# Row totals on another engine, another ranking of the instruction orders, and a shorter head

### Which function is being tuned?

```python
x = x + attn(layernorm(x))
x = x + ffn(layernorm(x))
# attn: q = rms_norm(x @ Wq) * gq, k = rms_norm(x @ Wk) * gk, v = x @ Wv, per head of 128 columns
#       softmax(causal(q @ k.T * 128 ** -0.5)) @ v, then @ Wo
# ffn:  (silu((x @ gate_w.T) * gate_s) * ((x @ up_w.T) * up_s)) @ down_w.T * down_s
```

### What was edited?

Four edits. The row total moves from GpSimd to ScalarE, in one step for a beat with one slot of keys, in two (`part`, `total`) for a beat with two slots. Ranks are no longer a small number per kind of step but the beat that a step belongs to less a lead (`AHEAD`). The model of the plan no longer lets steps that are listed in `PORT` on VectorE and GpSimd run at the same time; the chip is not told of it, only the order comes from it. The first normalization of the rows is spread: chunk 0 goes first, chunks 1 to 3 are due at beats 0, 12 and 28.5, each in its own buffer, the weights of the output projection and the feed-forward block come later. Some costs of the plan change too.

```diff
+PORT = {"dve": ("lo", "w_lo", "row_lo", "row_lo2", "norm", "norm2", "ff_lo", "ff_lo16", "gains"),
+        "pool": ("hi", "k_gain", "k_lo")}
+AHEAD = dict(score=7, max=2, exp=-4, bias=3, part=0.5, total=8, inverse=1, hi=-7, lo=-1.5, turn=0.5, q=10,
+             q_squares=3.5, q_hi=14, q_lo=10, q_scale=19, turn_q=14.5, pv=-15.5, out_hi=-4, out_lo=4.5, wo=5, x_add=-8)
+ROWS_DUE = (-100, 0, 12, 28.5)
+FF_DUE = (4, 14, 22)
+WEIGHTS_AHEAD = 48
+KV_AHEAD = 0
+NORM2_AFTER = 16.5
+OF_HEAD = ("score", "max", "exp", "bias", "part", "total", "inverse", "hi", "lo", "turn")
...
+def uses_port(step, engine):
+    return step[0] in PORT.get(engine, ())
+def place_of(step):
+    b = step[1] if step[0] in OF_HEAD else GH * step[1]
+    return b - AHEAD[step[0]]
...
+        self.rank[step] = place_of(step) if rank is None else rank
...
         def opens(step):
+            if uses_port(step, self.engine[step]):
+                return max(start_at[step], port_free - 0.12)
...
+            if uses_port(step, name):
+                port_free = clock[name]
...
-        add("sp", ("load_x", c), 0.6, (-9, -7, -6, -5)[c], lag=(5.8, 7.2, 8.8, 9.5)[c])
-        add("dve", ("stats", c), 1.7, 0, [("load_x", c)])
...
+        due = ROWS_DUE[c]
+        add("sp", ("load_x", c), 0.6, (-200, -190, -170, -150)[c], lag=(5.8, 7.2, 8.8, 9.5)[c])
+        add("dve", ("stats", c), 1.7, due, [("load_x", c), late("stats", c, 1), (None, ("w_lo", 0, W_Q), ("row_lo", 1), ("row_lo", 2))[c]])
...
-            add("pool", ("total", b), 0.29 if len(slots) == 1 else 0.67, 0, [("exp", b, len(slots) - 1), late("inverse", b, SMALL), late("total", b, 1)])
+            if len(slots) == 2:
+                add("act", ("part", b), 0.2, None, [("exp", b, 0), late("inverse", b, SMALL)], 0.2)
+            add("act", ("total", b), 0.2, None, [("exp", b, len(slots) - 1), late("inverse", b, SMALL), late("total", b, 1),
+                                                 ("part", b) if len(slots) == 2 else None], 0.2)
...
-                    if final:
-                        nc.gpsimd.tensor_scalar(total[:, a:a + 1], sums[:, a, 0:1], sums[:, a, 1:2], 2.0 ** -14,
-                                                ALU.add, ALU.mult).then_inc(total_done, 1)
-                    else:
-                        nc.gpsimd.tensor_scalar(total[:, a:a + 1], sums[:, a, 0:1], 2.0 ** -14, 1.0,
-                                                ALU.mult, ALU.mult).then_inc(total_done, 1)
...
+                elif kind == "part":
...
+                    act.wait_ge(pair_free[bank], count)
+                    nc.scalar.activation(part_sum[:, a:a + 1], sums[:, a, 0:1], ACT.Copy, scale=2.0 ** -14).then_inc(part_ready, 1)
+                elif kind == "total":
...
+                    if final:
+                        act.wait_ge(part_ready, parts_done(b + 1))
+                        nc.scalar.activation(total[:, a:a + 1], sums[:, a, 1:2], ACT.Identity, bias=part_sum[:, a:a + 1],
+                                             scale=2.0 ** -14).then_inc(total_done, 1)
+                    else:
+                        nc.scalar.activation(total[:, a:a + 1], sums[:, a, 0:1], ACT.Copy, scale=2.0 ** -14).then_inc(total_done, 1)
```

More of the change, by code:

```diff
@@ L74, in slots_done, with parts_done @@
     return sum(GH * len(score_slots(v)) for v in range(u)) + h * len(score_slots(u))
+def parts_done(b):
+    return sum(1 for c in range(b) if len(score_slots(c // GH)) == 2)
 def heads_at_once(u):
@@ L128, in add @@
     def add(self, engine, step, cost, rank, after=(), lag=None):
-        self.engine[step], self.cost[step], self.rank[step], self.lag[step] = engine, cost, rank, LAG[engine] if lag is None else lag
+        self.engine[step], self.cost[step], self.lag[step] = engine, cost, LAG[engine] if lag is None else lag
+        self.rank[step] = place_of(step) if rank is None else rank
         self.after[step] = [s for s in after if s is not None]
@@ L219, in make_plan @@
-    for g in range(GROUPS):
[L220 to L231, removed]
+        due = ROWS_DUE[c]
@@ new lines, in make_plan @@
+        add("sp", ("load_x", c), 0.6, (-200, -190, -170, -150)[c], lag=(5.8, 7.2, 8.8, 9.5)[c])
+        add("dve", ("stats", c), 1.7, due, [("load_x", c), late("stats", c, 1), (None, ("w_lo", 0, W_Q), ("row_lo", 1), ("row_lo", 2))[c]])
+        add("pool", ("root", c), 1.3, due, [("stats", c), late("root", c, 1)])
+        add("dve", ("norm", c), 1.35, due - 2, [("root", c), late("norm", c, 1)])
+        add("act", ("row_hi", c), 1.0, due, [("norm", c), late("row_hi", c, 1)])
+        add("dve", ("row_lo", c), 1.2, due - 2, [("row_hi", c), late("row_lo", c, 1)])
@@ new lines, in make_plan @@
+        add("sp", ("turn_rows", c), turned(16), due - 1, [("row_lo", c), late("turn_rows", c, 1)], 2.2)
+    add("dve", ("gains",), 1.4, -90, [("w_lo", 0, W_KV)])
+    for g in range(GROUPS):
+        for part, cost in ((W_KV, 0.75), (W_Q, 1.1), (W_O, 1.1)):
+            if g:
+                free = ("row_lo", NCH - 1) if (g, part) == (1, W_KV) else ("w_lo", g - (part == W_KV), (part - 1) % 3)
+                clear = (("kv", NCH * g - 1), ("q", NT * g - 1), ("wo", NT * g - 1))[part]
+                due = GH * NT * g - WEIGHTS_AHEAD + part
+            else:
+                free, clear, due = None, None, (-99, -97, -16)[part]
+            add("sp", ("load_w", g, part), 1.0, due if g else (-195, -180, -160)[part], [free], 4.0 + ((3.0, 5.0, 6.0)[part] if g == 0 else 0))
+            add("dve", ("w_max", g, part), cost + 0.35, due, [("load_w", g, part), ("v_lo", 0) if (g, part) == (0, W_O) else None])
+            add("pe", ("w_turn", g, part), 0.15, due - 3, [("w_max", g, part)])
+            add("dve", ("w_one", g, part), 0.45, due - 2, [("w_turn", g, part)])
+            add("pe", ("w_spread", g, part), 0.1, due - 3, [("w_one", g, part)])
+            add("dve", ("w_all", g, part), 0.15, due - 2, [("w_spread", g, part)])
+            add("dve", ("w_scale", g, part), 0.5, due - 1, [("w_all", g, part)])
+            add("act", ("w_hi", g, part), cost + 0.1, due, [("w_scale", g, part), clear])
+            add("dve", ("w_lo", g, part), cost + 0.1, due, [("w_hi", g, part)])
@@ L263, in make_plan @@
                 before = ("score", b, s - 1) if s else ("score", b - 1, len(score_slots((b - 1) // GH)) - 1) if b else None
-                add("pe", ("score", b, s), 0.00127 * w + (0.06 if s == len(slots) - 1 else 0.0), 1,
+                add("pe", ("score", b, s), 0.00127 * w + (0.06 if s == len(slots) - 1 else 0.0), None,
                     [before, ("turn_q", u), ("turn_k", NCH * g + (a + w - 1) // CHUNK)])
-                add("dve", ("max", b, s), 0.06 + 0.00104 * w, 0, [("score", b, s)])
@@ L267, in make_plan @@
-                add("act", ("exp", b, s), 0.235 + 0.000835 * w, 1,
+                add("dve", ("max", b, s), 0.06 + 0.00104 * w, None, [("score", b, s)])
+                add("act", ("exp", b, s), 0.235 + 0.000835 * w, None,
                     [("bias", b), ("lo", E_SPOT[b][1]) if E_SPOT[b][1] is not None else None, late("inverse", b, SMALL),
-                     ("exp", b, s - 1) if s else ("exp", b - 1, len(score_slots((b - 1) // GH)) - 1) if b else None])
-            add("dve", ("bias", b), 0.09 if len(slots) == 1 else 0.15, -1, [("max", b, s) for s in range(len(slots))] + [("q_scale", u)])
@@ L271, in make_plan @@
-            add("pool", ("total", b), 0.29 if len(slots) == 1 else 0.67, 0, [("exp", b, len(slots) - 1), late("inverse", b, SMALL), late("total", b, 1)])
-            add("dve", ("inverse", b), 0.08, 0, [("total", b), late("lo", b, SMALL), late("inverse", b, 1)])
+                     ("exp", b, s - 1) if s else ("exp", b - 1, len(score_slots((b - 1) // GH)) - 1) if b else None], 0.28)
+            add("dve", ("bias", b), 0.09 if len(slots) == 1 else 0.15, None, [("max", b, s) for s in range(len(slots))] + [("q_scale", u)])
@@ L273, in make_plan @@
+            if len(slots) == 2:
+                add("act", ("part", b), 0.2, None, [("exp", b, 0), late("inverse", b, SMALL)], 0.2)
+            add("act", ("total", b), 0.2, None, [("exp", b, len(slots) - 1), late("inverse", b, SMALL), late("total", b, 1),
+                                                 ("part", b) if len(slots) == 2 else None], 0.2)
+            add("dve", ("inverse", b), 0.08, None, [("total", b), late("lo", b, SMALL), late("inverse", b, 1)])
             gone = P_SPOT[b][1]
@@ L274, in make_plan @@
             m = heads_at_once(u)
-            add("pool", ("hi", b), 0.24 + 0.1075 * n, 1, [("inverse", b), late("hi", b, 1),
+            add("pool", ("hi", b), 0.24 + 0.1075 * n, None, [("inverse", b), late("hi", b, 1),
                                                           ("turn", last_of_turn(gone)) if gone is not None else None])
-            add("dve", ("lo", b), 0.115 + 0.134 * n, 2, [("hi", b), late("lo", b, 1)])
+            add("dve", ("lo", b), 0.115 + 0.134 * n, None, [("hi", b), late("lo", b, 1)])
@@ L278, in make_plan @@
```

(108 more changed lines are left out.)

60 lines of the change are left out of this document (28 added, 32 removed).

### Where does the old version spend its time?

How to read it: one execution, slowest core, us unless ns; L and a number is a source line. 1 busy time by engine, 2 the same in 40 slices (tenths; PEclk the granted TensorE clock), 3 DMA queues, 4 the chain that set the end, 5 groups by cost and what they waited for, 6 DMA issues and landing times.

```text
span 1233.2 us, 18481 instructions
## 1 busy us (share of the span) xinstructions
PE 1068.1 (87%) x5946; PEld 548.5 (44%) x5946; DVE 1018.8 (83%) x1764; ACT 629.5 (51%) x1723; POOL 677.4 (55%) x802
## 2 busy tenths in 40 slices
PE   1578889989888899998988999888989889899997
PEld 1244444444444444544444544345544444444554
DVE  7799898887878899887888997888787998984646
ACT  2676555554664455555654555456655454442332
POOL 2476666655854665666845665548666665450000
PEclk9799999999999999999999999999999999999999
DMA  7699999989838999999359999899379999995101
GB/s 171 123 200 182 195 189 164 189 153 171 130 66 158 199 190 176 176 177 182 64 112 187 189 172 182 156 183 171 57 144 197 181 189 189 180 177 98 27 18 35
DMA packets 690512, 187.94 MB, mean 152 GB/s; under 512 B 677488, under 2 KB 687600, under 8 KB 690416
## 3 DMA queue, kind: packets, MB, share of 16 engines
q1 hardware_dynamic: 688512, 186.50, 82.5%
q10 hardware_dynamic: 1904, 0.27, 0.2%
HBM read 12.13 MB, written 4.46 MB: 13 GB/s over the span
## 4 chain that ended last, share of the span: by engine, by line
PE 31%; DVE 26%; POOL 15%; issue 13%; DMA 10%; ACT 4%; SPq 1%; POOLq 0%; ACTq 0%; DVEq 0%
PE pair L1278 9%; DVE neg_max L1040 9%; DMA pT<-p 8%; DVE p L1066 8%; POOL p L758 6%; PE outT L1171 3%; PE outT L1173 3%; PE outT L1172 3%; PE pair L1171 2%; POOL q_root L729 2%; PE pair L1173 2%; PE pair L1172 2%; POOL total L743 2%; PE misc L1171 2%; PE misc L1173 2%
## 5 line engine op out<-in xcount | busy, mean ns | idle before, releaser
L862 ACT ACTIVATE e<-pair,bias,q_scale 128x1024 f32<-128x1024 f32 (+7 forms) x384 | 366.1, 957 | 355.5 <-DVE bias L1050 252.9
L1278 PE MATMUL pair<-kT,qT 128*128 128x512 f16 (+3 forms) x1920 | 419.2, 350 | 71.2 <-ACT e L862 50.0
L1066 DVE SCALAR_TENSOR_TENSOR p<-e,inv,p 128x128 f16<-128x128 f32 (+15 forms) x256 | 365.2, 1429 | 55.3 <-POOL p L758 54.7
L758 POOL TENSOR_SCALAR p<-e,inv 128x128 f16<-128x128 f32 (+15 forms) x256 | 318.6, 1247 | 152.4 <-DMA pT<-p 80.4
L1040 DVE TENSOR_REDUCE neg_max<-pair 128x1 f32<-128x1024 f32 (+7 forms) x384 | 342.2, 902 | 40.2 <-PE pair L1278 39.1
L1278 PEld LDWEIGHTS pair<-kT,qT 128*128 128x128 f16 x1920 | 168.3, 98 | 256.1 <-ACT e L862 99.2
L1171 PE MATMUL outT<-pT,v 128*128 128x512 f16 x544 | 206.2, 379 | 11.8 <-DMA pT<-p 6.8
L1173 PE MATMUL outT<-pT,v 128*128 128x512 f16 x544 | 206.1, 379 | 0.0
L1172 PE MATMUL outT<-pT,v 128*128 128x512 f16 x544 | 206.1, 379 | 0.0
L743 POOL TENSOR_SCALAR total<-sums 128x1 f32<-128x1 f32 x128 | 97.5, 762 | 146.8 <-ACT e L862 141.5
L1171 PE MATMUL misc<-w,out 128*128 128x256 f16 x256 | 70.7, 276 | 23.4 <-DVE out L1072 17.8
(11 more groups left out here) (157 smaller groups left out, 1467.6 us busy)
## 6 DMA issues: line engine op xcount, KB each, us to landing
pT<-p SPq DMA_TRANSPOSE x232, 5.2
kept_ff<-pT SPq DMA_DIRECT2D x6, 384.0 KB, 2.9
x<-in_L_attn_x_dram SPq DMA_DIRECT2D x4, 512.0 KB, 8.5
out_dram<-x SPq DMA_DIRECT2D x16, 128.0 KB, 1.8
w_raw<-in_L_attn_Wq_dram SPq DMA_DIRECT2D x3, 512.0 KB, 3.8
w_raw<-in_L_attn_Wo_dram SPq DMA_DIRECT2D x3, 512.0 KB, 4.4
qT<-q SPq DMA_TRANSPOSE x64, 3.4
w<-kept_ff SPq DMA_DIRECT2D x1, 768.0 KB, 4.7
```

Of the source, the lines that this page charges most:

```text
L758: nc.gpsimd.tensor_scalar(p16[:, at:at + n], src, inv[:, b % SMALL:b % SMALL + 1], 1.0, ALU.mult, ALU.mult).then_inc(p_hi, 1)
L862: nc.scalar.activation(e[:, at + start:at + start + width], pair_bank[bank][:, 0:width], ACT.Exp, bias=bias[:, a:a + 1], scale=q_scale[:, ...
L1066: nc.vector.scalar_tensor_tensor(out=p16[:, at + n:at + 2 * n], in0=e[:, E_SPOT[b][0]:E_SPOT[b][0] + n], scalar=inv[:, b % SMALL:b % SMALL ...
L1278: last = nc.tensor.matmul(pair_bank[bank][:, a:a + w], qT[:, u % QRING, GH * q_part + h, :], keys, start=(q_part, k_part) == (0, 0), stop= ...
```

### How long did it take before?

| what | value |
|---|---|
| time, median of 3 runs | 1235.93 us (1233.14 to 1236.71) |
| the profiled execution's own time | 1234.99 us |
| its span, first to last instruction | 1233.2 us |
| mean granted TensorE clock | 0.986 |
| busy: TensorE, VectorE, ScalarE, GpSimd | 1068.1, 1018.8, 629.5, 677.4 us |

### What was predicted before the run?

The prediction took attention as a ring with TensorE and VectorE nearly full, TensorE's 112 us of idle capping the stage's gain; 1236 - 30 (idle) + 5 (ScalarE) - 6 (head) = 1205 us, range 1172 to 1237 in 8 of 10 cases.

### What happened to the run time?

Faster: a run takes 4.5% less time than it did.

The changed kernel takes 1179.43 us in the median (1177.91 to 1181.96), against 1236.32 us of the kernel before in the same comparison: a ratio of 0.9547, with an interval of 0.9523 to 0.9570. The profiled execution's span went from 1233.2 to 1176.1 us.

What follows compares the result with a forecast made beforehand.

Steps and rivals of the forecast that it cites:

- Direction and range: Whole kernel: 1205 us predicted, 1172 to 1237 in 8 of 10 cases; faster 0.76, within 0.3% 0.07, slower 0.17.
- The forecast saving of 31 us: Whole kernel: from 1236 us, 30 off for TensorE's idle, 5 added for ScalarE, 6 off for the head, giving 1205.
- the 30 us off TensorE's idle time: Attention stage: of TensorE's 112 us of idle, 30 us were counted as gained, less 5 for ScalarE's additions.
- VectorE's wait of 55 us for the high part: Attention, VectorE's low part: waits 55 us, nearly all for GpSimd's high part; freed GpSimd time was to shorten that.
- 44 us of low parts longer than the plan's cost: Low parts on VectorE: 365 us against 321 by plan; keeping them apart from high parts may return part of 44.
- 1256 us as its price: Attention order: deferred parts and queued totals lose 0.1 us per beat over 256 beats, nothing gained; slower had 0.17.
- TensorE idle for 112 us: Attention, 62 to 1120 us: TensorE is busy 946 us, so 112 us of idle is all the stage can give back.
- ScalarE's additions: Row totals on ScalarE: 384 small instructions at about 0.2 us, 77 us, mostly hidden; 5 us lost ahead of exps.
- The head: First 62 us, TensorE idle 41: one chunk of rows first starts attention sooner; 6 us gained, not 41.
- The tail: End of the kernel, bound by TensorE: was to stay as it was.

### Why was the prediction right, and where its reasons were not?

The main cause of the 4.5% is the order of the instructions on the fixed queues, by ranks that fit the plan. With only the ranks of the kernel before replaced, and totals on GpSimd, no model of the port and the old head kept, it took 1190.3 us, a ratio of 0.9618: 3.8 of the 4.5%. TensorE's idle time fell by 40.5 us with the ranks alone, by 50 with the whole change. The 0.7% between the two is what totals, model of the port, head and changed costs of the plan add together; no run divides it among them.

Each part could also be undone in the changed kernel, with the numbers of the ranks chosen again, for little: totals back on GpSimd took 1185.4 us, no model of the port 1185.7 us, one rank for each kind of step instead of one by beat 1186.0 us. Their ratios to the kernel before are 0.2, 0.3 and 0.5% above that of the change, and the interval of each overlaps that of the change, so whether 3 to 6 us are lost there isn't settled.

- Direction and range (1172 to 1237 us) were right, but not for the reasons given: that the change had another part in it that gained was luck. The forecast saving of 31 us was too small: it was 57.
- The step that failed is the 30 us off TensorE's idle time that the prediction put down to totals leaving GpSimd and to the model of the port. Totals moved alone took 1224.1 us (0.94% by the ratio, some 10 us); the model of the port alone made the kernel 0.28% slower. Both were measured in an order that was not chosen for them, so each might give more in its own; with the ranks alone at 3.8 of 4.5%, it isn't needed for the gain.
- VectorE's wait of 55 us for the high part was to shorten with the time freed on GpSimd. It didn't by that: with the totals alone moved, GpSimd was 133 us less busy and VectorE's low part waited as long for the high part, 56.0 us against 54.7, while GpSimd itself stood idle ahead of its high parts, 236 us of it until VectorE's inverse came. With only the ranks replaced, and GpSimd as busy as before, that wait fell to 40.6 us. It came from the order, not from a full GpSimd.
- Within that step, 44 us of low parts longer than the plan's cost were thought to return in part if low and high parts were kept apart. The change took 8 us off them (365 to 357 us), and the two were not kept apart: they overlapped by 39 us before and by 46 after.
- The order was considered only as a risk, with 1256 us as its price. It was the gain. That there was room stood in a number that was read, TensorE idle for 112 us between 62 and 1120 us with no engine full. Where it stood was not looked at, and more than a quarter of it stood at the three switches from the widest beats of a group to the narrowest of the next: from unit 13 of a group to unit 1 of the next TensorE was idle 30.7 us before, 10.2 us with the ranks alone and 12.4 us with the change.
- The plan itself could have said so. Laid out without a chip, the plan of the kernel before ends at 1168.8 us by its own costs, and with only the ranks replaced at 1119.2: 50 us earlier, where the chip gave 45.
- ScalarE's additions were priced at 77 us of work and 5 us of time. They took 91 us, since the 128 totals of two slots took 295 ns each, and ScalarE became 72 us busier. Yet TensorE's wait for exps before scores fell from 50.0 to 29.9 us, so no loss of 5 us shows; no run measures their price by itself.
- The head was forecast to give 6 us of the 41 in which TensorE stands idle there, because the other chunks' work lands in a full stretch. The first exp starts 11.8 us sooner (at 36.3 us instead of 48.1), and at unit 13 of the first group 5.5 us are left. But with new ranks and the old head the first exp starts at 47.4 us and 4.6 us are gained at the same place (293.4 to 288.9). So the 5.5 us can't be put down to the shorter head, which no run has by itself.
- The tail was said to stay. It fell from 96.5 to 89.6 us, and to 89.5 us with the ranks alone. TensorE was idle 12.9 us of it and is now idle 7.4: the order did that too.

What stays open is which trait of a fitting order carries the gain. Ranks by beat don't, as such, since ranks by kind came within 0.5% in the changed kernel; no run has them chosen anew in the kernel before. And undoing a part without choosing ranks anew misleads: totals back cost 27 us in the order of the change, emptying the model of the port 42 us, the old ranks by kind 20 us, 89 us together out of a gain of 57. With numbers chosen again 21, 36 and 13 of those us came back, so most of each was misfit.

### What carries over to other kernels?

Where every engine runs a fixed queue and none is full, as here, the order is a tuning knob of its own: search it before moving work between engines, and price any other change only with the order laid out and chosen again for it. If the order comes from a plan with costs, compare first where the plans end. GpSimd's load fell by 133 us, and the kernel gained only 0.94% from it while the order around it stayed. To see where an order gains, cut both traces at the same pieces of work, not at the same times, and compare the idle time of the nearly full engine rather than the lengths.

### What was not expected of the hardware?

A GpSimd instruction of one element per partition waits for the end of VectorE's low part, an instruction with two SBUF inputs, when it starts inside one: the row totals of the kernel before took 0.91 us in the mean there, 2.36 us at worst, and 0.23 us with no low part beside them. VectorE's maximum, which reads PSUM, showed no such thing: 1024 columns took 1.22 us in the mean with a high part of GpSimd beside it and 1.21 us without. And that lock, although 113 totals waited for it, hardly mattered for the end: totals on ScalarE or on GpSimd, each in an order chosen for it, took 1179.4 and 1185.4 us, ratios of 0.9547 and 0.9571.
